# One 128-row array for the high and low reciprocals of the attention denominators

**Profile.** The page is one execution under the profiler, slowest core; times in us unless marked ns, Lnnn a source line. Parts: engine busy times, 40 slices in busy tenths (PEclk is TensorE's granted clock), DMA queues, the critical chain, the costliest instruction groups (busy, mean ns, idle before and its releaser), DMA issues. The chain is left out here.

```text
span 6176.2 us, 99194 instructions
## 1 busy us (share of the span) xinstructions
PE 5446.0 (88%) x33508; PEld 4500.6 (73%) x33508; DVE 3524.0 (57%) x5687; ACT 2851.0 (46%) x4642; POOL 2316.6 (38%) x1883
## 2 busy tenths in 40 slices
PE   6979898898998989889899898987999999999975
PEld 4766676776676777677667677766888888888864
DVE  4546556555654655655565465555666666666652
ACT  2333343433443333343343334435666766666642
POOL 1331331332333144143233314323555555555550
PEclk9989999998999999999999999998999999999987
DMA  5862323324323233332432323333444444444329
GB/s 171 242 184 96 121 96 124 118 81 136 126 99 127 94 117 108 116 115 81 136 118 99 127 92 105 112 101 123 148 151 160 151 149 160 159 145 139 116 87 408
DMA packets 481573, 824.37 MB, mean 133 GB/s; under 512 B 53181, under 2 KB 342022, under 8 KB 479104
## 3 DMA queue, kind: packets, MB, share of 16 engines
q1 hardware_dynamic: 424064, 698.98, 34.5%
q0 software_dynamic: 39680, 86.67, 4.3%
q10 hardware_dynamic: 17408, 33.56, 1.4%
HBM read 510.92 MB, written 331.11 MB: 136 GB/s over the span
## 5 line engine op out<-in xcount | busy, mean ns | idle before, releaser
L553 POOL TENSOR_TENSOR toep<-dwt,pwt 128x512 f32<-128x512 f32 x512 | 666.2, 1308 | 1005.4 <-PE V L698 942.9
L1402 PE MATMUL H<-rowt,w 128*128 128x512 f32 x3408 | 838.5, 403 | 67.3 <-ACT hid L1471 59.2
L1414 PE MATMUL Y<-w,hid 128*128 128x256 f32 x6816 | 819.9, 280 | 0.0
L1402 PEld LDWEIGHTS H<-rowt,w 128*128 128x128 f32 x3408 | 646.3, 192 | 236.9 <-ACT hid L1471 77.5
L1414 PEld LDWEIGHTS Y<-w,hid 128*128 128x128 f32 x6816 | 807.5, 188 | 0.1
L698 PE MATMUL V<-conv_hi_a,toep_hi_a 128*128 128x256 f32 x2048 | 623.0, 304 | 131.3 <-issue 79.4
L643 PE MATMUL G<-xn,wq 128*128 128x512 f32 x1536 | 676.2, 597 | 11.5 <-ACT xn L885 10.1
L698 PE MATMUL V<-conv_in,toep_hi_a 128*128 128x256 f32 x2048 | 596.6, 291 | 0.0
L643 PEld LDWEIGHTS G<-xn,wq 128*128 128x128 f32 x1536 | 287.9, 191 | 353.6 <-issue 337.8
L698 PEld LDWEIGHTS V<-conv_hi_a,toep_hi_a 128*128 128x128 f32 x2048 | 396.6, 194 | 163.7 <-issue 155.0
L1534 DVE TENSOR_TENSOR hid<-act_out,hid 128x512 fp32r<-128x512 f32 x568 | 371.4, 689 | 137.3 <-ACT hid L1471 137.0
(11 more groups left out here) (205 smaller groups left out, 11699.5 us busy)
## 6 DMA issues: line engine op xcount, KB each, us to landing
spill<-grid SPq DMA_DIRECT2D x192, 578.0 KB, 2.8
conv_in<-spill SPq DMA_DIRECT2D x384, 289.0 KB, 5.0
w1s<-in_w SPq DMA_DIRECT2D x71, 1024.0 KB
w2s<-in_w SPq DMA_DIRECT2D x71, 1024.0 KB, 6.0
xt<-in_x SPq DMA_DIRECT2D x128, 512.0 KB, 3.8
slots<-q SPq DMA_DIRECT2D x81, 536.0 KB, 10.3
rows<-slots SPq DMA_DIRECT2D x71, 536.0 KB, 3.6
q_rows<-qe SPq DMA_DIRECT2D x128, 256.0 KB, 2.3
```

Source lines behind the costliest of these rows:

```text
L553: nc.gpsimd.tensor_tensor(matrices(n // 2)[0][:, n % 2, :, :].rearrange("p q (c s) -> p q c s", c=8), dwt[:, t_ % 2, g, :].rearrange("p (q ...
L1402: last = mm(Hb[f % 4][:, :], w1[par][hw][:, k, 128 * f:128 * f + 128], rowt[par][hx][:, k, :], start=k + hw + hx == 0, stop=k + hw == 2)
L1414: last = mm(Yb[i][:, 256 * (j % 2):256 * (j % 2) + 256], hid[par][hh][:, f, 128 * j:128 * j + 128], w2[par][hw][:, f, :], start=f + hh + h ...
```

**Old kernel.**

| what | value |
|---|---|
| time, median of 3 runs | 6171.96 us (6165.91 to 6177.81) |
| the profiled execution: its time, its span | 6178.0 us, 6176.2 us |
| busy: TensorE (PE), its weight loads (PEld), VectorE (DVE), ScalarE (ACT) | 5446.0, 4500.6, 3524.0, 2851.0 us |
| spreading products (L764): 512, median of each | 387 ns at least, 397 to 480 |
| denominator products (L755): 512 records, two for each float32 product | 592 ns at least, 593 |
| reciprocals (L1120): 32 | 3346 ns |
| PE busy and granted clock, 1998 to 2012 us | 6.63 us, 0.62 |
| PE busy and granted clock, 2012 to 2040 us | 24.57 us, 0.79 |
| PE busy and granted clock, 2040 to 2070 us | 29.82 us, 1.00 |

**Task.**

```python
q = jax.nn.relu(qkv[:, :, :DIM])
k = jax.nn.relu(qkv[:, :, DIM:2 * DIM])
v = jnp.concatenate([v, ones], axis=2)
vk = jnp.einsum('bgdn,bgen->bgde', v, k)
out = jnp.einsum('bgde,bgen->bgdn', vk, q)
out = out[:, :, :DIM] / (out[:, :, DIM:] + EPS)      # DIM is 8
out = conv2d(out, w_proj)
```

**Change tried.** The two tiles of a pair now take 64 partitions each of the denominator bank: tile 0 the lower, tile 1 the upper, 16 rows for each group c. For tile i, array `rec[:, i, :]` holds the high parts on the tile's own 64 partitions and the low parts on the other 64, so that one 0-1 product with 128 rows adds both. VectorE makes each in two instructions of 64 partitions in place of one of 128.

```diff
@@ -749,20 +749,19 @@
                     else:
                         pe.wait_ge(v_out[r], b * 24 + 25)
                     for par in range(2):
-                        for c in range(4):
+                        for c in (0, 2, 1, 3):
                             if r == 0 and par == 0 and c >= 2:
                                 pe.wait_ge(q_in[c - 2], (b * (1, 3)[c - 2] + (1, 3)[c - 2]) * 16)
-                            last = mm(Vb[r % 2][32 * c:32 * c + 32, :], dn[:, c, 16 - 16 * par:48 - 16 * par],
-                                      tile_of(c, 2 * r + par), start=par == 0, stop=par == 1)
+                            last = mm(Vb[r % 2][64 * par + 32 * (c // 2):64 * par + 32 * (c // 2) + 32, :],
+                                      dn[:, c, 16 - 16 * (c % 2):48 - 16 * (c % 2)],
+                                      tile_of(c, 2 * r + par), start=c % 2 == 0, stop=c % 2 == 1)
                     last.then_inc(den_full, 1)
 
                 def attend(s):
                     pe.wait_ge(rec_done, b * (NT // 2) + s // 2 + 1)
                     for c in range(4):
                         o, done = bank(b, ("inv", s, c))
-                        for part in range(2):
-                            last = mm(o[:, :], spread[:, 2 * c + s % 2, :], rec[s // 2 % 2][:, part, :], start=part == 0, stop=part == 1)
-                        last.then_inc(done, 1)
+                        mm(o[:, :], spread[:, c, :], rec[s // 2 % 2][:, s % 2, :], start=True, stop=True).then_inc(done, 1)
 
                 def proj(s):
                     emptied(pe, b, ("inv", s, 3))
@@ -1118,8 +1117,14 @@
                 def recip(r):
                     dve.wait_ge(den_out, b * (NT // 2) + r + 1)
                     link(V.reciprocal(den[r % 2], den[r % 2]))
-                    link(V.tensor_copy(rec[r % 2][:, 0, :], den[r % 2]))
-                    V.tensor_tensor(rec[r % 2][:, 1, :], den[r % 2], rec[r % 2][:, 0, :], ALU.subtract).then_inc(rec_done, 1)
+                    for i in range(2):
+                        own = slice(64 * i, 64 * i + 64)
+                        ins = V.tensor_copy(rec[r % 2][own, i, :], den[r % 2][own, :])
+                    link(ins)
+                    for i in range(2):
+                        own, other = slice(64 * i, 64 * i + 64), slice(64 - 64 * i, 128 - 64 * i)
+                        ins = V.tensor_tensor(rec[r % 2][other, i, :], den[r % 2][own, :], rec[r % 2][own, i, :], ALU.subtract)
+                    ins.then_inc(rec_done, 1)
 
                 def attend(s):
                     for c in range(4):
@@ -1687,7 +1692,7 @@
     p, w = np.arange(128), np.zeros((128, 12, 128), np.float32)
     for c in range(4):
         for par in range(2):
-            w[32 * c + 16 * par + p // 8, 2 * c + par, p] = 1.0
+            w[64 * par + 16 * c + p // 8, c, p] = 1.0
     half, at = p // 16 % 2, 4 * (p % 16) + p // 32
     w[:, 9] = half[:, None] == half[None, :]
     w[:, 8] = w[:, 9] * (at[:, None] <= at[None, :])
```

**Outcome.** Change in run time: +1.1%.

The change made the kernel slower: 6241.67 us median of 4 runs (6232.2 to 6243.61) against 6170.57 us for the kernel before (now of 4 runs), a ratio of 1.011 (95% interval 1.0096 to 1.0125), about 71 us. The profiled execution is the quickest of the four, 6232.2 us. Lines of `attend` on VectorE have moved from L1127 to L1132.

What follows compares the result with a forecast made beforehand. TensorE, almost without a gap in the closing phase, was taken to set the end. Terms 5.2 - 2.2 + 3 = 6 us an image, 48 for eight, less some for slack and clock: 6207 us, 8 in 10 within 6160 to 6242.

Steps and rivals of the forecast that it cites:

- The denominators cost 5.2 us an image: TensorE's `dens` records: two blocks at once instead of four, seven steps for three; 2.6 + 1.3 + 1.3 us an image more.
- The spreading gains 2.2 us an image: TensorE's spreading products, eight to four: about 1.2 us gained at the first tile, 0.2 at the others, as VectorE empties banks.
- VectorE's extra work costs 3 us of 4 us an image: VectorE's split: one cast and one subtraction more per pair, about 1.0 us, bare before first tile, then delaying odd tiles.
- The strongest case for the other side: Block pairs overlap, TensorE keeps 0.85 us a tile for 64 tiles, VectorE's extra hides: 6118 us; faster given 0.16.

**Why the direction was right and the sum was not.**

The main cause: VectorE makes the split of each pair's reciprocals in two casts and two subtractions of 64 partitions in place of one of each on 128, and half the partitions take the same time (422 ns for a cast, 686 ns for a subtraction). That is 1.12 us more from an image's first reciprocal to its first spreading product (5.72 us for 4.60), and each of an image's four pairs pays about as much: with the new split and as many products as before, the closing phase is 0.7 us longer ahead of tile 0, 1.8 us at tile 1 and 1.2 us at each of tiles 3 and 5 (mean of seven images). TensorE meets the late VectorE in two places: at the PSUM banks of the spreading, which VectorE's multiplication empties, and, for 0.84 us ahead of tiles 3 and 5 in each of the seven images, at a bank that ScalarE empties only after VectorE's work behind the split.

Four kernels beside each other show the shares. With the denominators' layout alone the kernel took 6172.86 us (0.9987 times the kernel before), with the old split and one product, of the high parts alone, 6187.47 us (1.0015), with the new split and as many products as before 6227.39 us (1.008), with all of the change 1.011 times the kernel before. So the split is 0.0093 to 0.0095 of the 0.0110, some 57 us, and the products taken away are the rest, as a loss.

The prediction said 6207 us, 6160 to 6242, slower with a chance of 0.67. 6241.67 us is slower and lies at the upper edge. Of its three terms none had its size:

- *The denominators cost 5.2 us an image, because the second tile's column blocks must wait until the first tile's last product has been issued.* Wrong. With the new layout and order of the denominators alone the kernel took 6172.86 us against 6175.56, and the sixteen records take 1.92 us for 1.89. The records of both tiles start together, four abreast, past the products that stand between them in the program. The Trainium skill ("TensorEngine Tiling (Array Packing)", Tiling Modes, Key Properties) states that different tiles of the array can execute weight loads and products in parallel; the trace agrees, with the 1.92 us. The step that failed was to take "in order" for the whole engine; the trace shows it for each block alone.
- *The spreading gains 2.2 us an image, 1.2 of it at the first tile.* The argument was that VectorE frees the three PSUM banks more slowly than TensorE fills them. It was right as far as it went: VectorE empties a bank in 0.6 us, so most of the saved product time turns into a wait. (The sum slips: 1.2 and seven times 0.2 make 2.6, not 2.2. A product's share, put at 0.21 us, came out as 0.23 us at tiles 2 and 4.) But the wait was counted as free. At tiles 3 and 5 VectorE comes late anyhow; at tile 3, with three products for six and the late VectorE, TensorE idles 1.22 us instead of 0.17, its granted clock falls to 0.50, and the four product records behind it, the means of the next image, take 3.15 us for 1.96. In the change this happened in 5 and 7 of seven images at tiles 3 and 5; with two products and the same late VectorE in none, and 2.3 of the 2.8 us between these two kernels arise at these two tiles. At tile 0 the 1.2 us forecast were gained (1.20 us less from the first spreading product to `mu`) and lost at once, since `mu` took 1.28 us longer there. In the seven closing phases together the clock was at 0.50 for 222 us in the change, for 150 us with two products. The sign of the term was wrong: the closing phase grows by 2.8 us an image when the products go (144.8 to 147.6 us) under the new split, by 1.3 us under the old one (140.1 to 141.4). The Trainium skill ("TensorE: Matmul & The Clock Gate", A second HAM failure mode: psum-queue depth-cycling) tells of a kernel in which short idle times between groups of products, as PSUM banks are cycled, let the clock swing; the trace agrees at tile 3, with the 0.50 after 1.22 us, but at tiles 6 and 7 the clock stayed at 1.00 behind 1.36 us.
- *VectorE's extra work costs 3 us of 4 us an image, "about 1.0 us of issue for each pair".* Right cause, under-sized. All four pairs pay in full: with the new split and as many products as before the closing phase is 4.74 us longer (144.81 against 140.07 us), and that of image 8, which has no next image to normalise, 7.3 us. The prediction saw the way through the next odd tile's multiplication, and not the one through ScalarE. It was the term that carried the result.

So the prediction came out on the right side partly by luck: a cost that does not exist (42 us for the denominators) stood in for two that were missed: the full price of the split and the clock that falls. The strongest case for the other side, 6118 us, needed TensorE to keep its 0.85 us a tile; with the old split and one product it kept 0.23 us at tiles 2 and 4, and the closing phase was 1.3 us longer all the same.

What stays open: by the ratios the new split costs some 57 us (54 by the medians, 6227.39 less 6172.86), by the closing phases 7 times 4.74 and 7.3, that is 40 us. Outside the closing phase an image takes 371.9 us on average with the denominators alone and 373.4 us with the new split and two products, some 10 us in all; but it takes 372.7 us in the kernel before and 372.6 us in the change, which has the new split too, and single images of one kernel differ there by over 4 us (369.5 to 374.0). So no cost of the split is shown outside the closing phase. Why image 8 pays 7.3 us is not shown. Nor was the fall of the clock set by itself: the kernel with two products has less idle time, and more product time, both at once. And what lets the clock stay at 1.00 behind 1.36 us at tiles 6 and 7 is open.

**What to carry to other kernels.**

Before work is moved to fewer, fuller products, price what must lay out the operand: on VectorE an instruction on half the partitions costs what the whole costs, so writing two halves crosswise doubles it. Then look where the thinned engine would have to wait: if another engine frees its buffers, the saved time only becomes idle time, and on TensorE it can be paid again by the products behind it, as here at tiles 3 and 5, where 1.2 to 1.6 us of idle time stood ahead of the slow products. Follow a late engine through all that wait for it: here a third engine, ScalarE, passed the delay on. A program order that seems to serialise products of different column blocks need not do so; the start times of the records tell.

**What the runs showed of the hardware.**

Products on different blocks of 32 output columns started out of program order: in one `dens` of the change, eight records that read q, of both tiles of the pair, began at 2074.08 us and in the step after, before the first tile's records that read xn at 2074.94 us. On VectorE a cast of 64 x 512 took 422 ns and a subtraction 686 ns, 128 x 512 took 0.43 and 0.69 us. The slow clock is not a sure consequence of a gap: in the kernel with one product and the old split `mu` kept 1.95 us behind 0.89 us of idle time and took 3.52 us behind 1.36 us; in the change it was slow at tile 3 in five of seven images and fast in two, behind 1.22 us each time; and at tiles 6 and 7 of both kernels it kept 1.96 us or less behind 1.35 to 1.37 us in all seven images.
